# Attention, norm and a ternary feed-forward layer on eight cores: the residual's spill, w3's first five tiles and the stream around the norm are moved

**Profiler page.** The page is one execution under the profiler, slowest core; times in us unless marked ns, Lnnn a source line. Parts: engine busy times, 40 slices in busy tenths (PEclk is TensorE's granted clock), DMA queues, the critical chain, the costliest instruction groups (busy, mean ns, idle before and its releaser), DMA issues.

```text
span 1395.4 us, 18528 instructions; the slowest of 8 cores (1389.7 to 1395.4 us)
## 1 busy us (share of the span) xinstructions
PE 1273.9 (91%) x6689; PEld 619.2 (44%) x6822; DVE 849.6 (61%) x1209; ACT 446.1 (32%) x544; POOL 78.2 (6%) x150
## 2 busy tenths in 40 slices
PE   4999899998887874999999999999999999999995
PEld 1444555555554321444444444444444444444442
DVE  0222567777766333886766666666693567685855
ACT  0031577777677551033323232321000400000005
POOL 3000000000000001010000000000000000000000
PEclk9999999999998987999999999999999999999998
DMA  9999999999860999999877778777461944444426
GB/s 155 190 251 309 298 289 275 292 280 286 246 219 1 311 345 289 318 345 334 277 270 266 273 234 279 266 262 231 132 211 62 309 165 153 145 151 156 139 108 241
DMA packets 48185, 326.68 MB, mean 234 GB/s; under 512 B 5344, under 2 KB 5600, under 8 KB 11616
## 3 DMA queue, kind: packets, MB, share of 16 engines
q1 hardware_dynamic: 27072, 193.36, 42.6%
q0 software_dynamic: 21024, 132.13, 31.8%
HBM read 329.66 MB, written 16.78 MB: 248 GB/s over the span
## 4 chain that ended last, share of the span: by engine, by line
PE 73%; DMA 9%; DVE 7%; ACT 5%; issue 5%; POOL 0%; DVEq 0%; SPq 0%; ACTq 0%; POOLq 0%
PE ps L728 38%; PE ps L893 20%; DMA ST<-w_sb 6%; PE ps L362 5%; DMA X<-xT 3%; PE ps L318 3%; PE ps L302 3%; PE ps L422 2%; ACT PT L436 2%; PE ps L463 2%; DVE ACC L269 2%; DVE QT L372 1%; ACT X L924 1%; ACT ST L266 1%; DVE PT L445 1%
## 5 line engine op out<-in xcount | busy, mean ns | idle before, releaser
L728 PE MATMUL ps<-XT,QNL 128*128 128x512 bf16 x2383 | 525.1, 380 | 21.4 <-DVE QNL L534 18.8
L728 PEld LDWEIGHTS ps<-XT,QNL 128*128 128x128 bf16 x2432 | 238.5, 98 | 307.3 <-issue 22.2
L893 PE MATMUL ps<-W2Q,G 128*128 128x512 bf16 x1349 | 296.7, 379 | 9.1 <-DVE X L900 5.1
L893 PEld LDWEIGHTS ps<-W2Q,G 128*128 128x128 bf16 x1376 | 134.2, 98 | 171.3 <-issue 10.5
L534 DVE SCALAR_TENSOR_TENSOR QNL<-ST,SM,QNL 128x1024 bf16<-128x1024 f32 x152 | 195.2, 1284 | 15.8
L436 ACT ACTIVATE PT<-ps 128x768 bf16<-128x768 f32 (+3 forms) x176 | 148.7, 866 | 108.1 <-PE ps L422 105.2
L741 ACT ACTIVATE SIL<-ps,SM 128x512 f32<-128x512 f32 x66 | 45.2, 687 | 321.3 <-PE ps L728 301.7
L362 PE MATMUL ps<-X,WQ 128*128 128x512 bf16 x485 | 125.5, 381 | 16.1 <-DVE QT L372 14.2
L750 DVE SCALAR_TENSOR_TENSOR G<-ps,SM,SIL 128x512 bf16<-128x512 f32 x66 | 49.2, 750 | 126.9 <-PE ps L728 124.4
L532 DVE TENSOR_SCALAR QNL<-ST,SM 128x1024 bf16<-128x1024 f32 x152 | 113.5, 747 | 19.9 <-DMA ST<-w_sb 19.9
L266 ACT ACTIVATE ST<-ST 128x1024 f32<-128x1024 f32 (+1 forms) x76 | 104.0, 1369 | 42.0 <-DMA ST<-w_sb 42.0
(11 more groups left out here) (58 smaller groups left out, 672.7 us busy)
## 6 DMA issues: line engine op xcount, KB each, us to landing
ST<-w_sb SPq DMA_DIRECT2D x172, 1024.0 KB, 9.4
W2F<-w_sb POOLq DMA_DIRECT2D x80, 1024.0 KB, 8.2
X<-xT POOLq DMA_DIRECT2D x16, 512.0 KB, 49.9
WQ<-wq_sb POOLq DMA_DIRECT2D x16, 512.0 KB, 11.8
XR<-xq POOLq DMA_DIRECT2D x8, 1024.0 KB, 33.1
x1spill<-XR POOLq DMA_DIRECT2D x8, 1024.0 KB, 24.7
out<-X SPq DMA_DIRECT2D x7, 1024.0 KB, 4.2
W2F<-w_sb POOLq DMA_DIRECT2D x8, 768.0 KB, 6.3
```

Source lines behind the costliest of these rows:

```text
L728: t = put("pe", lambda e, ec=ec: e.matmul(bank(b), qn(k)[:, ec * 128:(ec + 1) * 128], XT[:, ec * 1024 + hf * 512:ec * 1024 + (hf + 1) * 51 ...
L893: return put("pe", lambda e: e.matmul(bank(t), G[hc][:, t * 128:(t + 1) * 128], W2Q[j % 3][:, hl * 512:(hl + 1) * 512], start=(hc == 0), s ...
```

**Timings so far.**

| | before |
|---|---|
| median of the runs | 1396.26 us |
| the profiled execution, its span | 1397.1 us, 1395.4 us |
| the cores of that execution | 1389.7 to 1395.4 us |
| TensorE matmul busy | 1273.9 us (91%) |
| VectorE, ScalarE busy | 849.6 us (61%), 446.1 us (32%) |
| granted TensorE clock, 440 to 520 us, 520 to 560 us | 0.91, 0.74 |
| granted TensorE clock, 560 to 1340 us | 1.00 |
| TensorE's longest wait between 380 and 560 us | 18.8 us, in the matmuls of L728, for `QNL` |
| its other waits there in L728 for `QNE` | 13.6 us in 5 |
| absolute sum of half a tile, VectorE (L269) | 1212 ns |
| the two steps of the ternary conversion of half a tile (L532, L534) | 747 ns, 1284 ns |
| a staging tile from issue to landing, whole span | 9.4 us (median) |

**Task.**

```python
def ternary_quant(w):
    s = jnp.mean(jnp.abs(w))
    return jnp.clip(jnp.round(w / s), -1.0, 1.0) * s    # forward value

x = layernorm(x + attention(x, Wq, bq, Wk, bk, Wv, bv))  # 16 heads of 128, 4 key/value groups, causal
h1 = x @ ternary_quant(w1).T                             # w1, w3: 5461 x 2048
h3 = x @ ternary_quant(w3).T
x = layernorm(x + (silu(h1) * h3) @ ternary_quant(w2).T) # w2: 2048 x 5461
```

**Change tried.** It changes five things.

- `KEEP = 5`: the sums' order becomes w1, then w3 from tile 5 on, then w3's tiles 0 to 4. These five stay in the five staging buffers, their sums are taken by VectorE, and their ternary step reads them there; their second visit leaves the stream. They are converted into `QNE`, and `QNL` begins with the sixth.
- Each `XR` block is written to DRAM as soon as the last head has been added into it. w2's staging waits for that, for the norm's read of `XR` and for the last sum tile.
- The last head takes two half tiles on ScalarE and two on VectorE for sums; `EARLY` and `LATE` move two tiles ahead of the norm, and two sum tiles after the norm are placed before the first SiLUs.
- A Sqrt on one column stands ahead of the norm's first Sqrt.
- In the last norm the Sqrt of block t is issued before the scaling of block t-1.

```diff
+    KEEP = 5
+    ab_tile = ([("w1", i) for i in range(NHC)] + [("w3", i) for i in range(KEEP, NHC)]
+               + [("w3", i) for i in range(KEEP)])
-    EARLY = [4, 3, 3]
-    LATE = [4, 2, 2, 3, 3, 3, 3]
+    EARLY = [4, 3, 5]
+    LATE = [4, 2, 2, 2, 2, 1, 5]
...
-    spq += [("w", k) for k in range(NF, NWT)]
+    spq += [("w", k) for k in range(NF + KEEP, NWT)]
...
             if kind == "a":
                 t_ab[i], ab_slot[i] = t, s
+                if i >= NAB - KEEP:
+                    k = NF + i - (NAB - KEEP)
+                    t_wt[k], wt_slot[k] = t, s
...
             if k == parts - 1:
-                slot_free[s] = toks
                 ab_done[which] = ab_done[which] + toks
-                pump()
+                if j < NAB - KEEP:
+                    slot_free[s] = toks
+                    pump()
...
+        if h == HH - 1:
+            for s in ss:
+                t_spl[s] = dma("pool", d_sp[s], XR[s][:], "spl%d" % s, [t])
...
     def qn_at(k):
-        return k % 4 if k < NF else 4 + (k - NF) % 4
+        return k % 4 if k < NF + KEEP else 4 + (k - NF - KEEP) % 4
...
     def act_steps(h):
-        return (1, 4, 6) if h < 12 else (1, 4, 6, 8)
+        return (1, 4, 6) if h < 12 else (1, 4, 6, 8) if h < 15 else (2, 4)
 
     def dve_steps(h):
-        return (2, 3, 4, 6, 8) if h < 14 else (2, 3, 6, 8)
+        return (2, 3, 4, 6, 8) if h < 14 else (2, 3, 6, 8) if h < 15 else (4, 5)
...
-            if u in act_steps(h) and not last:
+            if u in act_steps(h):
                 step(act_bg, "act")
...
-            elif u == 0:
-                bnst(6, 2)
-                bnst(7, 2)
+            elif u in (2, 3):
+                bnst(4 + u, 2)
+            elif u in dve_steps(h):
+                step(dve_bg, "dve")
...
+    put("act", lambda e: e.activation(col(SM, 120), col(CFT, C_EPS), AF.Sqrt), [t_cf])
     o_evac(HH - 1, 5)
...
+    for _ in range(LATE[0] - 2):
+        drain(abs_go("act", 1))
     for k in range(3):
         silu(k, 0)
...
     for k in range(3, NF):
         drain(quant(k))
-        for _ in range(LATE[k - 3] - (2 if k == 3 else 0)):
-            drain(abs_go("act", 1))
+        if k > 3:
+            for _ in range(LATE[k - 3]):
+                drain(abs_go("act" if ab_next[0] < NAB - KEEP else "dve", 1))
...
-    t_spl = [dma("pool", d_sp[s], XR[s][:], "spl%d" % s, [t_res[s], t_ab[NAB - 1]])
-             for s in range(8)]
...
-    w2_free = [[t_spl[s] for s in range(3, 8)] for _ in range(3)]
+    w2_free = [[x for s in range(3, 8) for x in (t_spl[s], t_xb[s])] + [t_ab[NAB - 1]]
+               for _ in range(3)]
...
             if c == 3:
-                ln2(t)
+
+                ln2_stats(t)
+                if t:
+                    ln2_out(t - 1)
+        if c == 3:
+            ln2_out(7)
```

More of the change, by code:

```diff
@@ L243, in pump @@
             sp_at[0] += 1
-            w, r = (("w1", i) if i < NHC else ("w3", i - NHC)) if kind == "a" else WT[i]
+            w, r = ab_tile[i] if kind == "a" else WT[i]
             t = dma("sp", ST[s][:], (d_w1 if w == "w1" else d_w3)[r], "st%d" % s,
@@ L472, in av @@
             q_free[h + 3] = [t]
-    t_res = [None] * 8
+    t_res, t_spl = [None] * 8, [None] * 8
     t_bn = {}
@@ L542, in quant @@
             qn_free[k] = [t_sc[NU * 4 * (k + 1) - 1]]
-        if k == NF:
+        if k == NF + KEEP:
             qn_free[4:8] = [slot_free[3], slot_free[3], slot_free[4], slot_free[4]]
@@ L581, in ln_stats, with ln_sqrt, ln_rstd @@
                 BNS[:, s * 24:(s + 1) * 24].rearrange("p (c k) -> p c k", k=6)), [t_bn[(s, 3)]])
-    def ln_scale(mv0, rstd0, nmr0, s, n, after):
+    def ln_sqrt(mv0, s, n, after):
+        mv = SM[:, mv0 + 2 * s:mv0 + 2 * (s + n)].rearrange("p (s k) -> p s k", k=2)
+        sd = SM[:, S_STD + s:S_STD + s + n].rearrange("p (s k) -> p s k", k=1)
+        return put("act", lambda e: e.activation(sd, mv[:, :, 1:2], AF.Sqrt, bias=col(CFT, C_EPS)),
+                   after + [t_cf])
+    def ln_rstd(mv0, rstd0, nmr0, s, n, t):
         mv = SM[:, mv0 + 2 * s:mv0 + 2 * (s + n)].rearrange("p (s k) -> p s k", k=2)
@@ L587, in ln_scale @@
                       for c0 in (S_STD, rstd0, nmr0)]
-        t = put("act", lambda e: e.activation(sd, mv[:, :, 1:2], AF.Sqrt, bias=col(CFT, C_EPS)),
-                after + [t_cf])
         t = put("dve", lambda e: e.reciprocal(rs, sd), [t])
@@ L592, in ln_scale @@
             nm, mv[:, :, 0:1], -1.0, rs, ALU.mult, ALU.mult), [t])
+    def ln_scale(s):
+        return ln_rstd(S_MV, S_RSTD, S_NMR, s, 4, ln_sqrt(S_MV, s, 4, t_var[s:s + 4]))
     t_var = [None] * 8
@@ L697, in _build_nc @@
                 bfree[b] = [t_ex[NST - 2 + b // 2]]
+    put("act", lambda e: e.activation(col(SM, 120), col(CFT, C_EPS), AF.Sqrt), [t_cf])
     o_evac(HH - 1, 5)
-    t = ln_scale(S_MV, S_RSTD, S_NMR, 0, 4, t_var[0:4])
+    t = ln_scale(0)
     t_nm[0:4] = [t] * 4
@@ L713, in _build_nc @@
     ln_stats((4, 5, 6, 7))
-    t = ln_scale(S_MV, S_RSTD, S_NMR, 4, 4, t_var[4:8])
+    t = ln_scale(4)
     t_nm[4:8] = [t] * 4
@@ L907, in grp_hcs, with ln2_stats @@
         return 4 if grp < 10 else 3
-    t_stats, out_t = [None] * 8, []
-    def ln2(t):
+    t_stats, t_std, out_t = [None] * 8, [None] * 8, []
+    def ln2_stats(t):
         tok = put("dve", lambda e: e.bn_aggr(
@@ L914, in ln2, with ln2_out @@
             BNS[:, t * 24:(t + 1) * 24].rearrange("p (c k) -> p c k", k=6)), [t_stats[t]])
-        tok = ln_scale(S_MV2, S_RSTD2, S_NMR2, t, 1, [tok])
+        t_std[t] = ln_sqrt(S_MV2, t, 1, [tok])
+    def ln2_out(t):
+        tok = ln_rstd(S_MV2, S_RSTD2, S_NMR2, t, 1, t_std[t])
         for lo, hi in ((0, 2048),) if t < 7 else ((0, 1024), (1024, 2048)):
```

**Outcome.** Change in run time: -1.5%.

| | before | after |
|---|---|---|
| median | 1397.3 us | 1375.13 us (1374.12 to 1375.45) |
| ratio to before | | 0.9847, 95% interval 0.9834 to 0.986 |
| the profiled execution, its span | 1397.1 us, 1395.4 us | 1375.45 us, 1373.9 us |
| cores of that execution | 1389.7 to 1395.4 us | 1366.0 to 1373.9 us |
| first w3 matmul, median of the 8 cores | 544.6 us | 521.4 us |

The kernel is 1.5% faster, 21.4 us by the ratio. The first w3 matmul comes 23.2 us earlier, and 2 us of that are given back behind it. On one chip, used for two of the experiments, cores 4 to 7 ran at a lower granted clock in every execution, whichever kernel ran, so of those two experiments cores 0 to 3 are read.

What follows compares the result with a forecast made beforehand. Weight-stream transfers were taken to bound the stretch before w3, TensorE everything behind it. 1396.3 - 20 (w3 start) - 3 (last norm) + 0.7 (table load saves 1.3, half tiles cost 2) = 1374 us, range 1367 to 1384.

Steps and rivals of the forecast that it cites:

- the first w3 tile is no longer fetched a second time after its sums: Before the first w3 matmul: the second fetch, 15.07 us from 527.75, goes; matmul at about 527 against 547.3, 20 us saved.
- The stretch between the norm and w3 is bound by the transfers, and what it saves reaches the end: First norm to first w3 matmul: transfer engines full at 308 to 353 GB/s, not TensorE; everything behind is TensorE-bound and moves along.
- 8 us from the landing of the last sum tile to the first w3 matmul: Before the first w3 matmul: 2.4 us for the sum, 1.5 for the scale, 4.1 for two ternary halves.
- Two tiles moved ahead of the norm are worth 3.35 us each, and the half tiles in the last head cost 2: Around the last head: 20 tiles remain instead of 22, last sum tile 6.7 us earlier; four added half tiles cost about 2.
- The spill goes into the hole: Before the first norm: the spill's 8 MB fill seven nearly idle transfer slices of 5.5 us, about 38 us.
- Table load 1.3 us: Ahead of the first norm: loading ScalarE's table there saves 1.3 us.
- The last norm's new order saves 3 us: Kernel's end: ScalarE's 2.9 us per row block includes about 0.8 round trip to VectorE; overlapping saves about 3 us.
- The danger of the kept tiles, that the next fetch waits for the fifth one's ternary step and TensorE starves: After the first w3 matmul: fetch waits some 22 us, wanted converted at 37; starving plus a slowed norm gives about 1400 us.

**Why the prediction was right, and where two errors cancelled.**

The prediction said 1374 us; 1375.13 was measured. The main cause of the gain is the one it named: the first w3 tile is no longer fetched a second time after its sums. Before, that fetch took 15.07 us behind the last sum tile and TensorE waited 18.8 us for the tile; after, it waits 5.4 us for the scale and 4.8 us for the tile. With the five kept tiles alone, nothing else changed, the kernel took 11.6 us less (ratio 0.9917, interval 0.9902 to 0.9932) and the first w3 matmul came 13.0 us earlier (531.65 for 544.6 us, medians of the cores). That is a little over half of the 21.4 us.

Point by point:

- *The stretch between the norm and w3 is bound by the transfers, and what it saves reaches the end.* Right. The engines stay full in it, at 299 to 359 GB/s by slices of 5.5 us, until the last sum tile has landed. In the kernel before they ran at 286 to 353 GB/s up to 523 us, and only at 156 and 259 in the two slices in which the second fetch began, so "full at 308 to 353" was read a little too smoothly. From the first w3 matmul to the end it took 848.0 us before and 850.0 after.
- *8 us from the landing of the last sum tile to the first w3 matmul.* Right: 8.3 us in the kernel after, 8.1 with the kept tiles alone.
- *Two tiles moved ahead of the norm are worth 3.35 us each, and the half tiles in the last head cost 2.* Right, net 4.7. With these tiles left where they were, the first w3 matmul came 4.8 us later and the kernel took 4.2 us more.
- *The spill goes into the hole.* It does, but the place is worth little once the tiles are kept. With the spill put back behind the last sum tile the kernel took 0.6 us more, within the intervals (1.4 us by the mean span of the eight cores). With the spill moved alone, the kernel took 2.7 us less: w2's loads, which had waited for the spill, started at once and shared the engines with the second fetch in its stead.
- *Table load 1.3 us.* In the traces the load of 1.28 us stands on the path at 420.8 us before, and runs ahead of the norm, at 416.0 us, after. It had no run of its own, so its 1.3 us are not shown.
- *The last norm's new order saves 3 us.* This step failed; the sum took ScalarE's cycle for the limit. The cycle did fall from 2.91 to 2.37 us a block. But before, a block of 1.05 MB every 2.91 us was already 360 GB/s, about as fast as the transfer engines then wrote, and after, the writes alone set the end: 8.39 MB took 25.5 us before and 25.8 after, on one core, from the first issue on, and 9.6 us of the writes lie behind ScalarE's last scaling. The first write is issued 6.4 us behind VectorE's first read of the last results before, and 6.8 to 8.5 us behind it after, since block 0 is scaled behind block 1's evaluation. With the old order put back, the part behind the first w3 matmul took 848.2 us, 1.8 less. The whole time was 0.8 us less by the ratio, within the intervals, and 0.3 us more by the mean span of the eight cores. So the term of -3 was +1 to +2 in the traces of the part it acts on, and nothing that the times can tell from zero.
- *What the sum left out.* In the sum the w3 start comes 19.3 us earlier, 20 less the 0.7 for table load and half tiles; it came 23.2 us earlier. Two small moves around the last head were in the diff and not in the sum. Two sum tiles taken ahead of the first SiLUs: put back, the kernel took 1.5 us more, 3.2 by the mean span of the eight cores. Two statistics that no longer stand ahead of a causal mask: alone, their move took 2.6 us off the mean span of cores 0 to 3, and before the move TensorE's granted clock was 0.83 over ten microseconds there, against 1.00 after it. Neither is clear of the noise in the w3 start itself, which differed by 1.1 us between two traces of the same instructions. The sum had 3.9 us too little gain at the w3 start and 5 us too much behind it (3 forecast, 2 lost); the two nearly cancelled, and that the total came out within 1.1 us is luck.
- *The danger of the kept tiles, that the next fetch waits for the fifth one's ternary step and TensorE starves.* The wait is real, and TensorE just misses starving. The fetch of the sixth w3 tile lies on the chain of after, from 544.97 to 556.4 us, its conversion ends at 560.7, and TensorE had waited 0.2 us. With the spill put back behind the last sum tile that wait was 0.2 to 1.9 us by core, so a slower load there is not free.

The parts measured one at a time do not add up exactly: 11.6 for the kept tiles, 4.2 for the two tiles, 0.6 for the spill, 1.5 for the early sums, about 2 for the statistics, less about 1 for the last norm, is 18.9 of 21.4. By the mean span of the eight cores the same parts are 11.4, 5.7, 1.4, 3.2, 2.6 (cores 0 to 3) and 0.3, which is 24.6 of 22.5. The table load and the errors of each ratio (0.0010 to 0.0017, 1.4 to 2.4 us) cover the rest either way.

**What to carry to other kernels.**

Data that a statistic has to pass over and a later step needs again should be passed over last, so that it is still there when the statistic is known: reorder the pass before touching bandwidth. Moving a transfer out of a full stretch gains only if nothing else is queued behind it for the same stretch; look at what it released. Before shortening an engine's cycle at the end of a kernel, divide the bytes still to be written by the rate that the trace shows, and see when the first write can be issued; a shorter cycle behind a later first write can be a loss. Before reading a difference of 1 or 2 us from two traces, look how far two traces of the same instructions lie apart.

**What the runs showed of the hardware.**

- A wait of 2.03 us on TensorE in an otherwise busy head was followed by matmuls at half the granted clock (0.95 us for two of 512 columns, against 0.54), so that an order on VectorE worth 1.3 us of its own queue cost more than that. Of TensorE's clock levels, 2.4 and 1.2 GHz, the stretch of 405 to 415 us had the lower one for a third of the time.
- In the last pass the granted clock fell again on some cores and not on others of the same execution, behind the same wait of 2.0 us for `W2Q` (core 0 before: 80 matmuls in 17.43 us; core 0 after: 80 in 19.11). The old order of the last norm did not feel it, the first write came 6.4 us behind the first read on every core; the new one, which waits for block 1, did: 6.8 us on the two cores with the full clock and 8.3 to 8.5 on the six without.
- A core's transfers, full with reads, moved 338 and 345 GB/s over 480 to 500 us on core 0, before and after, and 8.39 MB of writes took 25.8 us, which is 325 GB/s. With the spill's writes beside the reads, over 415 to 435 us of the kernel after, the eight cores moved 345 to 386 GB/s. The Trainium skill, "DMA: Bandwidth & Descriptors", section Specifications, gives about 358 GB/s as the limit of a core towards HBM. The reads and the writes by themselves stay below it in these figures; with both at once four of the eight cores, at 369 to 386 GB/s, are above it.
- The switch of ScalarE's table cost 1.28 us before the first Sqrt, which then started at once (416.00 and 417.29 us in the kernel after). The Trainium skill, "ScalarE: Activation LUTs", section What ACT_TABLE_LOAD costs, adds a drain of about 1.38 us to a load of the same length. No drain is seen in this trace: the load follows the activation before it by 0.02 us, and the next activation follows the load by 0.01 us.
